# Second layer's product turned back into three PSUM banks, and unread matmuls moved

## The chip, the cores and the metric

The kernel runs on one core of one Trainium2 chip. The metric is the device time of one execution in microseconds (us), as the median of several runs; a lower number is better. All data is float32, and a float32 matmul of TensorE (PE) appears in the trace as two passes, each with a weight load of its own (engine PEld). The other engines are VectorE (DVE), ScalarE (ACT), GpSimd (POOL) and SyncE (SP), which here only issues transfers.

## The reference

The input `x` has the shape (1, 128, 128, 32). Four layers follow each other, and each adds its result to `x`. Cut to what matters, with weights, biases and masks named `w`, `b` and `m`:

```python
x = x + L0(gn(x)); x = x + L1(gn(x)); x = x + L2(gn(x)); x = x + L3(gn(x))

def layer(x):                                  # the common form
    z = layernorm(x)                           # over the 32 channels
    left  = (z @ w1 + b1) * m * sigmoid(z @ w2 + b2)
    right = (z @ w3 + b3) * m * sigmoid(z @ w4 + b4)
    t = einsum('bikc,bjkc->bijc', left, right) # one 128x128x128 product per channel
    L0:  (layernorm(t) @ wv + bv) * sigmoid(z @ wg + bg)
    L1:  t + sigmoid(t @ og + b) * (layernorm(t) @ op + bias)
    L2:  (layernorm(t) * sigmoid(z @ wg)) @ wo
    L3:  sigmoid(z @ wg) * (layernorm(t) @ wo)
```

`gn` normalises each channel over all positions. The second layer (L1 here, `l == 1` in the code) is the only one whose output gate is computed from the product `t` itself and that adds `t` to the result.

## The kernel before, in words

Everything stays in SBUF. `xT` holds `x` as 128 partitions (4 groups of 32 channels) by 4096 columns, worked on in eight chunks of 512 columns (`T = 8`). The order of every engine's instructions is the order in which the code writes them; semaphores tie the engines together. A layer has these stages:

- **Norm over all positions.** DVE takes statistics of each chunk of `xT` (L581 for the input, L871 inside a layer's end), joins them (L611, `mv`), and PE averages them over the groups with matmuls of one column (L951 for the mean, L954 for the variance). DVE finds the scale in a chain of tiny instructions and writes the first half chunk of `xg` (L640). Meanwhile PE runs *unread matmuls*, whose results nobody reads: `keep_warm` (L915, 512 columns) and `keep_warm_shortly` (L921, 128 columns). Their number ahead of each layer's norm is `WARM_BEFORE_NORM`.
- **Projections and gating** of eight chunks (L976 to L1004 on PE, L399 to L410 on ACT, L691 on DVE, the mask on POOL, L341, and for two half chunks on DVE, L732).
- **The product**: 32 matmuls into four PSUM banks (L1062), copied to SBUF as `product` by ACT (L459) and squared for the second norm (L466). Eight more matmuls sum the last channels (L1069).
- **The second norm's scale**: a chain of small DVE instructions (L792 to L577) that ends in a scale per position; then DVE scales the product chunk by chunk (L862, `z2`).
- **The layer's end**, by chunks: PE transposes the scaled chunk (L1106), ACT copies it (L492), PE projects it (L1115), DVE applies the gate (L891, `y`), POOL adds it to `xT` (L372), DVE takes the statistics for the next layer (L871). DVE adds the last chunk itself (L905).

In the second layer the unscaled product is needed too. PE transposes it chunk by chunk into one PSUM bank, `raw_ps` (bank 6; L1087), ACT copies it out as `prodT` (L480), PE computes the gate from it (L1092) into banks 2 and 3 in turn, ACT applies the sigmoid (L415), and POOL adds `prodT` to `xT` (L368, chunks 0 to 6; DVE adds chunk 7 itself, L897). Five chunks are turned back ahead of the scaled chunks (`RAW_AHEAD = 4`), the others inside the loop. Each transposition waits until the copy of the chunk before it has emptied the bank:

```python
def product_back(t):
    if t >= 1:
        pe.wait_ge(s_prodT, t)
```

The third layer (`GATE_FIRST`) applies its gate ahead of the last projection; there PE runs five gate matmuls (L1034) after the product and then waits for DVE's first scaled chunk.

Of the kernel before, what the change touches and what calls it, by code (L numbers as in the profile page):

```python
# [34 lines left out]
ACT = mybir.ActivationFunctionType  # L35
# [3 lines left out]
N = 128  # L39
# [17 lines left out]
EARLY_GATES = 3  # L57


WARM_BEFORE_NORM, WARM_AFTER_NORM, WARM_BEFORE_Z, WARM_BEFORE_PRODUCT = (7, 4, 5, 4), 2, 1, 1  # L60
RAW_AHEAD = 4
EPS = 1e-5

MASKED = (True, True, True, False)
# [15 lines left out]
def build(nc, x_d, mask_d, const_d, w_in_d, w_out_d, vec_d, bias_d, out_d):  # L80
    with ExitStack() as ctx:
# [83 lines left out]
        last_ps = ps[:, 6:8]  # L165
        shift_ps = ps[:, 0, P * GATE_FIRST.index(True):]
        sum_ps = ps[:, 1, N:2 * N]
        raw_ps = ps[:, 6]

        s_const, s_w_in, s_w_out = sem("s_const"), sem("s_w_in"), sem("s_w_out")  # L170
        s_mask, s_store = sem("s_mask"), sem("s_store")
# [58 lines left out]
        def chunk(a, t):  # L230
            return a[:, CH * t:CH * (t + 1)]
# [144 lines left out]
        def _(act):  # L376
            act.wait_ge(s_set, 2)
            act.activation(warm[:], warm_in[:], ACT.Sigmoid)
            for l in range(LAYERS):
# [32 lines left out]
                def output_gate(t):  # L412
                    act.wait_ge(s_gate_ps, T * l + t + 1)
                    bias = product_gate_bias if GATE_FROM_PRODUCT[l] else 0.0
                    act.activation(chunk(gateT, t), ps[:, gate_banks(l)[t]], ACT.Sigmoid, bias=bias).then_inc(s_gate, 1)  # L415
# [61 lines left out]

                def product_back(t):
                    act.wait_ge(s_pT, t + 1)
                    act.activation(chunk(prodT, t), raw_ps, ACT.Copy).then_inc(s_prodT, 1)  # L480

                def normed_back(t):
                    act.wait_ge(s_z2ps, T * l + t + 1)
# [12 lines left out]
                    act.activation(chunk(y, t), last_ps[:, t % 2], ACT.Copy).then_inc(s_y, 1)  # L496

                if GATE_FROM_PRODUCT[l]:
                    product_back(0)
                    for t in range(RAW_AHEAD):  # L500
                        product_back(t + 1)
                        output_gate(t)
                else:
                    for t in range(early, T):
                        output_gate(t)
# [16 lines left out]
        def _(vector):  # L522
# [85 lines left out]
            for l in range(LAYERS):  # L608
# [267 lines left out]
                for t in range(T):  # L876
                    vector.wait_ge(s_gate, T * l + t + 1)
                    if GATE_FIRST[l]:
                        vector.wait_ge(s_z2T, T * l + t + 1)
                        if t >= 2:  # L880
                            vector.wait_ge(s_last, t - 1)
                        vector.tensor_tensor(u[:, t % 2], normed_bank(l, t), chunk(gateT, t), ALU.mult).then_inc(s_u, 1)
                    else:
                        vector.wait_ge(s_out, outs(l) + t + 1)
                        if GATE_FROM_PRODUCT[l]:

                            if t < T - 1:
                                vector.wait_ge(s_xp, t + 1)
                            else:
                                vector.wait_ge(s_xp_last, 1)  # L890
                        vector.scalar_tensor_tensor(chunk(y, t), out_ps[:, t % 2], out_shift[:, l:l + 1], chunk(gateT, t),  # L891
                                                    ALU.add, ALU.mult).then_inc(s_y, 1)
                    if t + at_once < T - POOL_NORMS[l]:
                        norm_product(t + at_once)
                    if t == T - 2 and GATE_FROM_PRODUCT[l]:
                        vector.wait_ge(s_prodT, T)
                        vector.tensor_tensor(chunk(xT, T - 1), chunk(xT, T - 1), chunk(prodT, T - 1),  # L897
                                             ALU.add).then_inc(s_xp_last, 1)
                    if t >= lag:
                        statistics(t - lag)  # L900
# [10 lines left out]
        def _(pe):  # L911
# [6 lines left out]
            def keep_warm_shortly(n):  # L918

                for _ in range(n):  # L920
                    pe.matmul(pos_ps[:, 0, 0:N], xT[:, 0:P], xT[:, 0:N], start=True, stop=True)  # L921
# [24 lines left out]
            for l in range(LAYERS):  # L946
# [7 lines left out]
                pe.matmul(norm_ps[:, 1, 0:1], average, mv[:, 1:2], start=True, stop=True).then_inc(s_gvar, 1)  # L954
                if l == 0:
                    input_biases([0])
                    keep_warm_shortly(5)
                else:
                    keep_warm(WARM_AFTER_NORM, pos_ps[:, 0])

# [69 lines left out]
                def project_gate(t):  # L1030
                    if t == 0:
                        pe.wait_ge(s_wgate, l + 1)
                    weights = w_gate[:, l].rearrange("p g c -> p (g c)")
                    pe.matmul(gate_bank(t), weights, chunk(zT, t), start=True, stop=True).then_inc(s_gate_ps, 1)  # L1034
# [40 lines left out]
                if not GATE_FROM_PRODUCT[l]:  # L1075
                    for t in range(early, T):
                        project_gate(t)


                pe.wait_ge(s_prodsb, 2 * NB * (l + 1))  # L1080

                def product_back(t):
                    if t >= 1:
                        pe.wait_ge(s_prodT, t)
                    for b in range(BL):
                        i0 = IC * t + G * b
                        last = pe.transpose(raw_ps[:, N * b:N * (b + 1)], product[:, i0:i0 + G], ident)  # L1087
                    last.then_inc(s_pT, 1)

                def product_gate(t):  # L1090
# [31 lines left out]
                    pe.matmul(last_ps[:, t % 2], w_out[:, l].rearrange("p g c -> p (g c)"), u[:, t % 2], start=True, stop=True).then_inc(s_last, 1)  # L1122

                if GATE_FROM_PRODUCT[l]:
                    product_back(0)
                    for t in range(RAW_AHEAD):
                        product_back(t + 1)
                        product_gate(t)
                ahead = 4 if GATE_FIRST[l] else 2
                for t in range(ahead):  # L1130
                    normed_back(t)
# [61 lines left out]
```

## Time and profile before

| | us |
|---|---|
| median of 3 runs (299.85 to 300.22) | 300.19 |
| the profiled execution | 299.54 |
| its span, first to last instruction | 297.7 |
| PE busy in it | 269.7 (91%) |
| DVE busy | 242.1 (81%) |
| ACT busy | 180.8 (61%) |
| POOL busy | 139.7 (47%) |

The profiled execution took 1.84 us more than its span, before the first and after the last instruction. Busy shares are means over stages that have different limits, so a change in one stage is read from the rows of that stage: which wait ended last there. In timeline rows the first number is the start in us from the span's start, the second the length; `xN` counts instructions (for PE passes, two per float32 matmul), and the bracket tells how long the engine had been idle and what released it. A stretch's matmul count is thus twice the code's count, except for transposes, which take one pass.

### The profile page before, as it was taken

The numbers are of one execution on the slowest core, as the hardware profiler recorded it, in microseconds if no ns is written. First come the engines' busy times: TensorE is split into PE (matmuls) and PEld (weight loads), VectorE is DVE, ScalarE is ACT, GpSimd is POOL, SyncE is SP. The second block draws the span as 40 slices with busy tenths as digits, with TensorE's granted clock in tenths as the row PEclk, the third lists the DMA queues.
The fourth block names the chain that finished last, engine by engine and source line by source line (L and its number), as shares of the span: only waits on it lengthen the run. The fifth ranks groups of instructions, "written<-read, shape, count | busy, mean of one in ns | idle before, by whom it ended". The sixth has DMA issues, their size and how long they took to land.

```text
span 297.7 us, 4882 instructions
## 1 busy us (share of the span) xinstructions
PE 269.7 (91%) x1630; PEld 186.8 (63%) x1630; DVE 242.1 (81%) x744; ACT 180.8 (61%) x317; POOL 139.7 (47%) x125
## 2 busy tenths in 40 slices
PE   4999889999988997799999899899799899899894
PEld 2576676785555786684654678659354477669451
DVE  4589997698969997588687899857998799945964
ACT  1078656775336875487631697559592678669541
POOL 0114877437900569277590047836885000005385
PEclk9999999999999999999999999999999999999999
DMA  7500000000000000000000000000000000000015
GB/s 231 203 1 2 0 2 1 2 0 1 0 2 0 0 4 0 3 0 0 0 2 0 1 2 0 2 0 2 1 1 0 0 3 0 2 0 2 0 71 211
DMA packets 3049, 5.62 MB, mean 19 GB/s; under 512 B 465, under 2 KB 593, under 8 KB 3026
## 3 DMA queue, kind: packets, MB, share of 16 engines
q1 hardware_dynamic: 3026, 5.33, 5.0%
q8 instruction: 13, 0.21, 0.3%
q14 instruction: 10, 0.08, 0.1%
HBM read 3.23 MB, written 2.10 MB: 18 GB/s over the span
## 4 chain that ended last, share of the span: by engine, by line
PE 43%; DVE 41%; ACT 9%; issue 4%; DMA 1%; DVEq 0%
PE ps L1004 9%; DVE operands L691 7%; PE ps L1062 6%; PE ps L1115 6%; DVE rs L649 5%; DVE zp L684 4%; PE ps L915 4%; PE ps L976 3%; PE ps L1034 3%; PE ps L988 3%; ACT product L459 2%; DVE bn L871 2%; PE ps L1092 2%; ACT sq L466 2%; PE ps L1106 2%
## 5 line engine op out<-in xcount | busy, mean ns | idle before, releaser
L341 POOL TENSOR_TENSOR operands<-operands,mask 128x512 f32<-128x512 f32 x42 | 53.5, 1287 | 56.2 <-DVE operands L691 38.4
L1004 PE MATMUL ps<-w_operand,zT 64*128 64x256 f32 x512 | 66.1, 391 | 1.6 <-DVE operands L691 0.6
L1004 PEld LDWEIGHTS ps<-w_operand,zT 64*128 64x128 f32 x512 | 48.6, 186 | 12.7 <-issue 9.7
L691 DVE TENSOR_TENSOR operands<-ps,sig 128x512 f32<-128x512 f32 x64 | 42.9, 685 | 8.9 <-ACT sig L410 8.6
L410 ACT ACTIVATE sig<-ps 128x512 f32<-128x512 f32 x64 | 38.1, 596 | 19.3 <-PE ps L1004 19.2
L386 ACT ACTIVATE xg<-xT,gbias,gscale 128x512 f32<-128x512 f32 (+1 forms) x32 | 24.6, 780 | 35.2 <-DVE gbias L637 35.2
L372 POOL TENSOR_TENSOR xT<-xT,operands 128x512 f32<-128x512 f32 x28 | 35.8, 1285 | 3.9 <-DVE operands L891 2.6
L976 PE MATMUL ps<-const,xg 128*128 128x128 f32 x256 | 35.6, 285 | 2.1 <-ACT xg L386 1.1
L976 PEld LDWEIGHTS ps<-const,xg 128*128 128x128 f32 x256 | 30.7, 191 | 10.9 <-issue 4.3
L915 PE MATMUL ps<-xT 128*128 128x512 f32 x60 | 30.3, 641 | 4.0 <-DMA xT<-in_x 4.0
L1062 PEld LDWEIGHTS ps<-operands 128*128 128x128 f32 x256 | 29.0, 192 | 5.7 <-issue 5.2
L1062 PE MATMUL ps<-operands 128*128 128x128 f32 x256 | 29.5, 276 | 2.8 <-DVE operands L732 2.8
L349 POOL TENSOR_TENSOR sig<-sq 128x512 f32<-128x512 f32 x4 | 5.1, 1272 | 55.4 <-ACT sq L466 55.4
L403 ACT ACTIVATE zT<-ps,inv_c 128x512 f32<-128x512 f32 x32 | 21.9, 685 | 10.6 <-PE ps L988 10.5
L988 PE MATMUL ps<-const,zp 128*128 128x128 f32 x128 | 21.0, 285 | 7.6 <-DVE zp L684 5.2
L1106 PEld LDWEIGHTS ps<-const,operands 128*128 128x128 f32 x128 | 15.3, 141 | 18.3 <-issue 15.9
L891 DVE SCALAR_TENSOR_TENSOR operands<-ps,out_shift,gateT 128x512 f32<-128x512 f32 x24 | 18.0, 749 | 10.1 <-PE ps L1115 5.5
L1115 PE MATMUL ps<-zp,w_out 128*128 128x512 f32 x48 | 24.6, 605 | 0.7 <-ACT zp L492 0.7
L459 ACT ACTIVATE product<-ps 128x512 f32<-128x512 f32 x32 | 21.6, 674 | 5.8 <-PE ps L1062 5.8
L988 PEld LDWEIGHTS ps<-const,zp 128*128 128x128 f32 x128 | 13.5, 141 | 16.7 <-DVE zp L684 9.8
L492 ACT ACTIVATE zp<-ps 128x512 f32<-128x512 f32 x24 | 14.1, 597 | 15.0 <-PE ps L1106 15.0
L1034 PE MATMUL ps<-zT,w_gate 128*128 128x512 f32 x48 | 22.8, 608 | 0.0
(127 smaller groups left out, 458.0 us busy)
## 6 DMA issues: line engine op xcount, KB each, us to landing
xT<-in_x SPq DMA_DIRECT2D x8, 256.0 KB, 4.2
out<-xT SPq DMA_DIRECT2D x8, 256.0 KB, 2.0
w_in_raw<-in_w_in SPq DMA_DIRECT2D x1, 320.0 KB, 5.4
w_out_raw<-in_w_out SPq DMA_DIRECT2D x1, 320.0 KB, 5.8
const<-in_const SPq DMA_DIRECT2D x1, 259.0 KB
mask<-in_mask SPq DMA_DIRECT2D x1, 192.0 KB, 5.5
vec<-in_vec SPq DMA_DIRECT2D x1, 10.5 KB
bias_row<-in_bias SPq DMA_DIRECT2D x1, 2.5 KB
```

The costliest lines, as they stand in the source:

```text
L341: pool.tensor_tensor(half, half, m, ALU.mult).then_inc(s_masked, 1)
L372: pool.tensor_tensor(chunk(xT, t), chunk(xT, t), chunk(y, t), ALU.add).then_inc(s_xnew, 1)
L410: act.activation(sig[:, h].rearrange("p b (o k) -> p b o k", k=G), half_of(h, 1), ACT.Sigmoid).then_inc(s_sig, 1)
L459: act.activation(product[:, :, CB * b:CB * (b + 1)], bank.rearrange("p c i -> p i c"), ACT.Copy).then_inc(s_prodsb, 1)
L691: vector.tensor_tensor(to, half_of(h, 0), sig[:, h].rearrange("p b (o g) -> p b o g", g=G), ALU.mult).then_inc(s_op, 1)
L915: pe.matmul(bank, xT[:, 0:P], chunk(xT, 0), start=True, stop=True)
L976: last = pe.matmul(to, xg[:, p % 2, s], centre, start=True, stop=True)
L988: last = pe.transpose(zt_ps[:, N * b:N * (b + 1)], zp[:, p % 2, G * b:G * (b + 1)], ident)
L1004: last = pe.matmul(to, z, w_operand[own, l], start=True, stop=True)
L1034: pe.matmul(gate_bank(t), weights, chunk(zT, t), start=True, stop=True).then_inc(s_gate_ps, 1)
L1062: last = pe.matmul(in_ps[:, b % 4, N * c:N * (c + 1)], operands[:, C + ch], operands[:, ch], start=True, stop=True)
L1115: pe.matmul(out_ps[:, t % 2], w_out[:, l].rearrange("p g c -> p (g c)"), z2T[:, t % 2], start=True, stop=True).then_inc(s_out, 1)
```

## The change

Six edits, all in the order of work:

1. Ahead of the first layer's norm there are 5 unread matmuls of 512 columns in place of 7, and after its variance 4 short ones in place of 5.
2. In the second layer the unscaled product is turned back into banks 6, 4 and 5 in turn; three chunks are transposed at once (`RAW_AT_ONCE = 3`), before the first gate matmul, and chunks 3 and 4 after the first and second gate. Chunks 5 to 7 use bank 6 as before. ACT's order follows.
3. In the second layer PE's wait ahead of the first of these transposes asks for one signal less: for the last copy of the product and no longer for the last square.
4. DVE adds the product's last chunk to `xT` after gating chunk 4 (`t == T - 4`), in place of after chunk 6.
5. In the third layer one unread matmul of 512 columns into bank 4 stands between the five gate matmuls and the transposes of the scaled chunks, behind a wait for all signals of the product's copies.
6. The banks' names: `raw_ps` becomes the tuple `raw_banks`.

In the diff the pieces stand in the order constants, ACT, DVE, PE; PE's loop over `RAW_AT_ONCE` changes as ACT's does, with `product_gate` for `output_gate`, and is left out.

```diff
-WARM_BEFORE_NORM, WARM_AFTER_NORM, WARM_BEFORE_Z, WARM_BEFORE_PRODUCT = (7, 4, 5, 4), 2, 1, 1
-RAW_AHEAD = 4
+WARM_BEFORE_NORM, WARM_AFTER_NORM, WARM_BEFORE_Z, WARM_BEFORE_PRODUCT = (5, 4, 5, 4), 2, 1, 1
+RAW_AHEAD, RAW_AT_ONCE = 4, 3
...
-        raw_ps = ps[:, 6]
+        raw_banks = (6, 4, 5, 6, 4, 6, 6, 6)
...
                 def product_back(t):
                     act.wait_ge(s_pT, t + 1)
-                    act.activation(chunk(prodT, t), raw_ps, ACT.Copy).then_inc(s_prodT, 1)
+                    act.activation(chunk(prodT, t), ps[:, raw_banks[t]], ACT.Copy).then_inc(s_prodT, 1)
...
                 if GATE_FROM_PRODUCT[l]:
-                    product_back(0)
+                    for t in range(RAW_AT_ONCE):
+                        product_back(t)
                     for t in range(RAW_AHEAD):
-                        product_back(t + 1)
                         output_gate(t)
+                        if t + RAW_AT_ONCE <= RAW_AHEAD:
+                            product_back(t + RAW_AT_ONCE)
...
-                    if t == T - 2 and GATE_FROM_PRODUCT[l]:
+                    if t == T - 4 and GATE_FROM_PRODUCT[l]:
                         vector.wait_ge(s_prodT, T)
...
                 if l == 0:
                     input_biases([0])
-                    keep_warm_shortly(5)
+                    keep_warm_shortly(4)
...
-                pe.wait_ge(s_prodsb, 2 * NB * (l + 1))
+                if GATE_FIRST[l]:
+                    pe.wait_ge(s_prodsb, 2 * NB * (l + 1))
+                    keep_warm(1, in_ps[:, 0])
+                pe.wait_ge(s_prodsb, 2 * NB * (l + 1) - (1 if GATE_FROM_PRODUCT[l] else 0))
                 def product_back(t):
-                    if t >= 1:
-                        pe.wait_ge(s_prodT, t)
+                    before = [k for k in range(t) if raw_banks[k] == raw_banks[t]]
+                    if before:
+                        pe.wait_ge(s_prodT, before[-1] + 1)
+                    to = ps[:, raw_banks[t]]
```

Line numbers in the changed kernel are 2 higher up to L969 and 8 higher from the transposes of the product on. On PE in the second layer, between the product's sums and the first projection, the order was this (L1087 transposes the unscaled product, L1092 is the gate, L1106 transposes the scaled chunks, L1115 projects):

```order
L1069 MATMUL ps<-operands 128x128 x8
L1087 MATMUL ps<-const,product 128x128 x8
L1092 MATMUL ps<-operands,w_product_gate 128x512
L1087 MATMUL ps<-const,product 128x128 x4
L1092 MATMUL ps<-operands,w_product_gate 128x512
L1087 MATMUL ps<-const,product 128x128 x4
L1092 MATMUL ps<-operands,w_product_gate 128x512
L1087 MATMUL ps<-const,product 128x128 x4
L1092 MATMUL ps<-operands,w_product_gate 128x512
L1106 MATMUL ps<-const,operands 128x128 x8
L1115 MATMUL ps<-zp,w_out 128x512
```

and on PE in the changed kernel at the same place (L1095, L1100, L1114 and L1123 in the same roles):

```order
L1071 MATMUL ps<-operands 128x128 x8
L1095 MATMUL ps<-const,product 128x128 x12
L1100 MATMUL ps<-operands,w_product_gate 128x512
L1095 MATMUL ps<-const,product 128x128 x4
L1100 MATMUL ps<-operands,w_product_gate 128x512
L1095 MATMUL ps<-const,product 128x128 x4
L1100 MATMUL ps<-operands,w_product_gate 128x512 x2
L1114 MATMUL ps<-const,operands 128x128 x8
L1123 MATMUL ps<-zp,w_out 128x512
```

The third chunk's transposes moved ahead of the first gate, the fourth's and fifth's each one gate earlier, and the third and fourth gate now follow each other.

On DVE at the second layer's end, from gating chunk 6 on, the order was this (L891 gates, L897 adds the product's last chunk, L871 takes statistics, L905 adds the last chunk of `y`):

```order
L891 SCALAR_TENSOR_TENSOR operands<-ps,out_shift,gateT 128x512
L897 TENSOR_TENSOR xT<-xT,operands 128x512
L871 BN_STATS bn<-xT 128x6
L891 SCALAR_TENSOR_TENSOR operands<-ps,out_shift,gateT 128x512
L871 BN_STATS bn<-xT 128x6
L905 TENSOR_TENSOR xT<-xT,operands 128x512
```

and on DVE in the changed kernel, from gating chunk 4 on:

```order
L893 SCALAR_TENSOR_TENSOR operands<-ps,out_shift,gateT 128x512
L899 TENSOR_TENSOR xT<-xT,operands 128x512
L873 BN_STATS bn<-xT 128x6
L893 SCALAR_TENSOR_TENSOR operands<-ps,out_shift,gateT 128x512
L873 BN_STATS bn<-xT 128x6
L893 SCALAR_TENSOR_TENSOR operands<-ps,out_shift,gateT 128x512
```

The addition moved two gated chunks earlier; the number and kinds of DVE's instructions are the same.

## Rows read from the trace of the kernel before

**Rows 1.** The page: chain that ended last, by engine; granted clock in 40 slices

```profile
PE 43%; DVE 41%; ACT 9%; issue 4%; DMA 1%; DVEq 0%
...
PEclk9999999999999999999999999999999999999999
```

**Rows 2.** Timeline, first layer's norm: start, length, engine, line, operation, idle before

```profile
3.95 8.53 PE L915 MATMUL ps<-xT 128*128 128x512 f32 x14 [3.95 <-DMA xT<-in_x]
...
7.53 0.34 PEld L915 LDWEIGHTS ps<-xT 128*128 128x128 f32 x1 [0.52 <-issue]
...
8.38 0.27 PEld L915 LDWEIGHTS ps<-xT 128*128 128x128 f32 x1 [0.52 <-issue]
...
10.18 0.19 PEld L915 LDWEIGHTS ps<-xT 128*128 128x128 f32 x1 [0.24 <-issue]
10.42 0.37 DVE L611 BATCH_NORM_AGGREGATE mv<-bn 128x2 f32<-128x48 f32 x1
10.61 0.19 PEld L915 LDWEIGHTS ps<-xT 128*128 128x128 f32 x1 [0.24 <-issue]
10.71 0.10 DVE L586 SCALAR_TENSOR_TENSOR shift<-vec 128x4 f32<-128x4 f32 x1
...
12.32 0.28 PE L951 MATMUL ps<-mv,const 128*128 128x1 f32 x2
...
12.64 0.16 DVE L615 TENSOR_TENSOR gdev<-mv,ps 128x1 f32<-128x1 f32 x1 [1.77 <-PE ps L951]
...
15.62 1.86 PEld L976 LDWEIGHTS ps<-const,xg 128*128 128x128 f32 x16 [0.27 <-DVE xg L640]
```

**Rows 3.** Windows: stretch, its length, busy us (count) by engine, PEclk, DMA

```profile
15.62:22.34 6.72, 6.44 (x44) 5.38 (x45) 5.46 (x25) 5.25 (x10) 1.35 (x2) 1.00 0.00 1
...
212.40:214.10 1.70, 0.01 (x1) 0.00 (x0) 1.70 (x10) 0.60 (x1) 1.70 (x3) 1.00 0.00 0
```

**Rows 4.** Timeline, the third layer's norm, where PE waits for DVE

```profile
159.18 0.37 DVE L611 BATCH_NORM_AGGREGATE mv<-bn 128x2 f32<-128x48 f32 x1
...
159.61 0.38 PE L951 MATMUL ps<-mv,const 128*128 128x1 f32 x2 [0.31 <-DVE mv L611]
...
160.03 0.15 DVE L615 TENSOR_TENSOR gdev<-mv,ps 128x1 f32<-128x1 f32 x1 [0.47 <-PE ps L951]
```

**Rows 5.** Timeline, second layer, from the product's end to the first projection

```profile
132.15 0.66 PE L1087 MATMUL ps<-const,product 128*128 128x128 f32 x4
...
132.85 0.60 ACT L480 ACTIVATE operands<-ps 128x512 f32<-128x512 f32 x1 [0.75 <-PE ps L1087]
...
133.50 0.66 PE L1087 MATMUL ps<-const,product 128*128 128x128 f32 x4 [0.69 <-ACT operands L480]
...
137.25 3.07 DVE L862 TENSOR_TENSOR operands<-product,ps 128x512 f32<-128x512 f32 x5
...
138.12 1.02 PE L1092 MATMUL ps<-operands,w_product_gate 128*128 128x512 f32 x2
...
139.18 0.69 ACT L415 ACTIVATE gateT<-ps,vec 128x512 f32<-128x512 f32 x1 [0.17 <-PE ps L1092]
139.76 1.08 ACT L492 ACTIVATE zp<-ps 128x512 f32<-128x512 f32 x2
140.41 0.30 PEld L1115 LDWEIGHTS ps<-zp,w_out 128*128 128x128 f32 x2 [0.63 <-ACT zp L492]
```

**Rows 6.** Timeline, second layer's end: DVE's and POOL's last additions

```profile
151.56 0.75 DVE L891 SCALAR_TENSOR_TENSOR operands<-ps,out_shift,gateT 128x512 f32<-128x512 f32 x1 [0.80 <-ACT gateT L415]
...
152.39 4.24 POOL L372 TENSOR_TENSOR xT<-xT,operands 128x512 f32<-128x512 f32 x3 [0.32 <-DVE operands L891]
...
154.82 0.69 DVE L897 TENSOR_TENSOR xT<-xT,operands 128x512 f32<-128x512 f32 x1
```

**Rows 7.** Timeline, second layer's masks: POOL and DVE on two SBUF operands at once

```profile
121.00 1.29 POOL L341 TENSOR_TENSOR operands<-operands,mask 128x512 f32<-128x512 f32 x1 [1.37 <-DVE operands L691]
...
121.82 1.02 DVE L732 TENSOR_TENSOR operands<-operands,mask 128x512 f32<-128x512 f32 x1
```

More of the change, by code:

```diff
@@ L1077, in _ @@
                         project_gate(t)
-                pe.wait_ge(s_prodsb, 2 * NB * (l + 1))
+                if GATE_FIRST[l]:
+                    pe.wait_ge(s_prodsb, 2 * NB * (l + 1))
+                    keep_warm(1, in_ps[:, 0])
+                pe.wait_ge(s_prodsb, 2 * NB * (l + 1) - (1 if GATE_FROM_PRODUCT[l] else 0))
                 def product_back(t):
-                    if t >= 1:
-                        pe.wait_ge(s_prodT, t)
+                    before = [k for k in range(t) if raw_banks[k] == raw_banks[t]]
+                    if before:
+                        pe.wait_ge(s_prodT, before[-1] + 1)
+                    to = ps[:, raw_banks[t]]
                     for b in range(BL):
                         i0 = IC * t + G * b
-                        last = pe.transpose(raw_ps[:, N * b:N * (b + 1)], product[:, i0:i0 + G], ident)
+                        last = pe.transpose(to[:, N * b:N * (b + 1)], product[:, i0:i0 + G], ident)
                     last.then_inc(s_pT, 1)
@@ L1124, in _ @@
                 if GATE_FROM_PRODUCT[l]:
-                    product_back(0)
+                    for t in range(RAW_AT_ONCE):
+                        product_back(t)
                     for t in range(RAW_AHEAD):
-                        product_back(t + 1)
                         product_gate(t)
+                        if t + RAW_AT_ONCE <= RAW_AHEAD:
+                            product_back(t + RAW_AT_ONCE)
                 ahead = 4 if GATE_FIRST[l] else 2
```

## The prediction

> **What bounds the kernel now.** I read the page's chain first: PE and DVE hold it in nearly equal shares, ACT a tenth [rows 1]. So no engine is the bound as such, and each edit has to be read at its own place: who was waited for there. I then read the timelines of the three places.
>
> At the first layer's norm PE is late. Its seven unread matmuls (14 passes) begin when the first chunk lands at 3.95 and hold PE until 12.32, while DVE has the joined statistics at 10.42 + 0.37 = 10.79 [rows 2]. DVE then sits idle for 1.77 until the mean comes back. The passes are 0.85 apart up to 8.38 (8.38 - 7.53) and 0.43 apart later (10.61 - 10.18). The granted clock reads full (2.4 GHz) in every slice [rows 1], but a pitch that halves is what 1.2 and then 2.4 GHz would give, so here I trust the pitch.
>
> In the second layer, between the product and the first projection, PE and ACT alternate over one bank: transposes at 132.15, copy at 132.85, next transposes only at 133.50, with 0.69 of idle ended by that copy [rows 5]. DVE meanwhile finishes the norm's scale and starts scaling at 137.25. The last gate of this stretch starts at 138.12, so PE reaches the scaled chunks after they are ready.
>
> In the third layer PE idles between the gates and the scaled chunks: 1.70 us with 0.01 busy [rows 3].
>
> **The change part by part.** All sums are made on the profiled execution (299.54, span 297.7); the median is 0.65 above it, and I carry the difference over.
>
> *Fewer unread matmuls at the start.* Two matmuls are four passes at the later pitch: 4 x 0.43 = 1.71. PE is then free at 12.32 - 1.71 = 10.61, before `mv` at 10.79, so DVE becomes the limit. How PE answers when it waits shows in the third layer: `mv` ready at 159.18 + 0.37 = 159.55, mean matmul at 159.61, DVE goes on at 160.03, 0.48 after `mv` [rows 4]. Here that gives 10.79 + 0.48 = 11.27 in place of 12.64: **1.37 gained**. Everything behind it hangs on this chain. PE also waits there for the constants; DVE needed them too and used them at 10.71 without idling [rows 2], so they had landed. Bounds: 1.71, if `mv` is ready earlier or the pitch halves later in other runs; 0, if a transfer that the unread matmuls hid is late. I take 1.37.
>
> *One short unread matmul fewer after the variance.* PE's first weight load behind them waits 0.27 for DVE's half chunk [rows 2]. They are covered by DVE's chain: 0, and without that cover at most two short passes.
>
> *Three banks in the second layer.* A pass of 512 columns takes 0.43, so a gate (two passes) takes 0.86 and four transposes of 128 columns (one pass) 0.43. The first transposes start at 132.15 as now, since the product's sums hold PE until then; the dropped signal could save the 0.2 that the last square takes, and nothing waits for that in the end (below). Twelve transposes end at 133.44; the first copy (132.85 + 0.60) lets the first gate start at 133.50, as the row of 133.50 shows. From there no wait ends late: copies two and three follow the first directly, and bank 6 is free again by then. Four gates and two groups of transposes take 4 x 0.86 + 2 x 0.43 = 4.30, until 137.80. The last gate starts at 136.94 in place of 138.12. The scaled chunk is ready at 137.25 plus its share of the five, some 0.65: 137.90. So DVE now arrives last, by 0.1. Its transposes start at 137.96 and ACT can copy them 0.70 later (132.85 - 132.15), at 138.66; ACT's sigmoid in front starts 1.06 after the last gate (139.18 - 138.12), at 138.00, and frees ACT 0.58 later (139.76 - 139.18). So the copy starts at about 138.7, not 139.76, and the projection 0.65 behind it: **1.06 gained**. It can hardly be more, as DVE's chain does not move; it can be 0 if PE and ACT lose the interleaving. The loop behind has the same instructions, and shifts. POOL's first additions of `prodT` come earlier and have nothing to wait for; the later ones follow the loop.
>
> *DVE's last addition of the product, two chunks earlier.* From 151.56 on DVE has no idle until the next norm, so moving an instruction inside that stretch gains **0**. It has a price: chunk 5's gated result comes up to 0.6 later, PE's last projection needs the output bank that this frees, and the unread matmuls ahead of the third layer's norm stand behind it. PE has 0.31 to spare there [rows 4], so the loss lies between 0 and 0.3; I take 0.05. The addition also meets POOL. Where DVE met POOL with two SBUF operands on both sides, DVE's instruction, issued at 121.82, ended at 122.84, 0.55 after POOL's (121.00 + 1.29): it waited for POOL [rows 7]. In its new place it would start at 152.23, and POOL's next addition starts at 152.39 [rows 6], as POOL waits for the same gated chunk. DVE comes first by 0.16, and POOL waits, as it does now.
>
> The Trainium skill (SBUF — State Buffer, section "Who interferes with whom") has it that a DVE instruction with two SBUF inputs and a GpSimd one that reads SBUF exclude each other for a whole instruction, and that the one issued first wins. The trace agrees [rows 7]; by that rule the order of these two is a matter of 0.16.
>
> *The unread matmul in the third layer.* It needs 0.86 of PE in an idle of 1.70 [rows 3], behind signals that came long before: 0. If that cover were gone it would cost 0.86; it could gain only if the clock fell in this pause, and no row shows that.
>
> Sum: 1.37 + 1.06 - 0.05 = 2.38, so 297.2 for an execution like the profiled one and 300.19 - 2.38 = **297.8** for the median.
>
> **The rivals.**
>
> *Slower: the clock.* The unread matmuls keep PE busy; with four passes fewer the pace could fall back to half in the pauses of the first norm and stay there until the dense projections. From 15.62 to 22.34 PE is busy 6.44 of 6.72 us [rows 3]; at half pace these passes need 6.44 more, less the 0.28 of idle: about 6.2. That gives 297.8 + 6.2 = 304.0, and it decides from 2.38 + 0.6 = 3.0 on, half of that stretch. For it: the pitch shows that PE starts slow. Against it: the pitch halves at 8.4, two us before the shorter run ends, and in the third layer PE's 1.7 us of pause cost nothing. Chance 0.04.
>
> *Slower: transposes do not hold the clock.* Twelve transposes now stand in a row. If the pace halved through them until the first projection, 5.6 us of work (1.3 + 4.3) would take 11.2, and the copy would come at about 144, 4.5 later than now: 300.19 - 1.37 + 4.5 = 303.3. Against it: sixteen transposes follow the third layer's pause with the clock column at full. Chance 0.01. The Trainium skill (TensorE: Matmul & The Clock Gate, "Part 4: PE-mode transpose") holds that transposes do not count as busy time for the clock; no row here shows the clock falling for it.
>
> *Only the start pays.* DVE falls behind POOL in the moved addition (its wait is then up to a POOL addition, 1.29 [rows 7], in a stretch without slack), or the three banks only move PE's wait: 300.19 - 1.37 + 0 to 0.3 = 298.8 to 299.1. Chance 0.11.
>
> *Only the second layer pays*, because a transfer and not PE is last at the first norm: 300.19 - 1.0 = 299.2. Chance 0.07.
>
> *The edits do nothing,* both waits being replaced: 300.2. Chance 0.02.
>
> *More than forecast*: the start gives its 1.71 and the third layer's pause something besides: 297.0 to 297.3. Chance 0.05.
>
> **How the numbers follow.** The forecast has the remaining 0.70, with a range of its own of 297.3 to 298.4 (the start between 1.0 and 1.71). Down to 297.0 and up to 299.1 the range takes in the case above the forecast and the one in which only the start pays; outside are some 0.15. 0.2% is 0.6 us, about what a measurement of this kernel can tell from no change. Faster (below 299.6): 0.70 + 0.11 + 0.07 + 0.05, less a little for a worse mixture, 0.92; within: 0.03; slower: 0.05.
>
> **What would show it.** At the first norm PE's mean matmul should start some 0.06 after `mv` and DVE's idle fall from 1.77 to about 0.4; if PE idles there for a transfer, the start is misjudged. In the second layer the transposes should come as twelve in a row, PE should have no idle from the first gate on, and its first scaled transposes should wait for DVE, with DVE's scaling at the same distance from the product as now. At that layer's end DVE should be dense, its moved addition short (about 0.6), and the mean matmul of the third layer within 0.1 of `mv`. The third layer should keep its length. Passes 0.85 apart anywhere behind 9 us would make the prediction wrong.

## The result, and the profile after

| | before | changed |
|---|---|---|
| median, first comparison (6 executions each) | 300.14 | 297.60 |
| ratio, with its 95% interval | | 0.9933 (0.9913 to 0.9953) |
| median, second comparison (31 and 10) | 299.79 | 297.94 |
| ratio, with its 95% interval | | 0.9958 (0.9933 to 0.9982) |
| profiled execution | 299.54 | 297.61 |
| its span | 297.7 | 295.8 |

The changed kernel is faster by about 2 us, 0.4 to 0.7%. The forecast was 297.8. The profiled execution became 1.93 us shorter, where the sum had 2.38. The second comparison's interval is wide because single executions of the changed kernel lie at 299 to 300.6; the experiments show what goes with that. A ratio weighs all executions and is not the quotient of the two medians; one execution of the one-bank kernel further down, at 303.79 us, was in a slower state of the chip and is left out of its ratio.

The page of the changed kernel (span; busy time by engine; the chain that ended last, by engine):

```profile
span 295.8 us, 4874 instructions
...
PE 268.9 (91%) x1626; PEld 186.4 (63%) x1626; DVE 242.1 (82%) x744; ACT 180.9 (61%) x317; POOL 139.5 (47%) x125
...
DVE 43%; PE 38%; ACT 11%; issue 4%; DMA 2%; SPq 1%; DVEq 0%
```

PE's share of the chain fell from 43% [rows 1] to 38%, and DVE's rose by two points: where PE was late, DVE now is.

The timeline of the first layer's norm in the changed kernel, beside [rows 2] (start, length, engine, line, operation, idle before):

```profile
10.07 0.19 PEld L917 LDWEIGHTS ps<-xT 128*128 128x128 f32 x1 [0.24 <-issue]
10.82 0.37 DVE L613 BATCH_NORM_AGGREGATE mv<-bn 128x2 f32<-128x48 f32 x1
...
11.34 0.35 PE L953 MATMUL ps<-mv,const 128*128 128x1 f32 x2 [0.24 <-DVE mv L613]
...
11.73 0.15 DVE L617 TENSOR_TENSOR gdev<-mv,ps 128x1 f32<-128x1 f32 x1 [0.47 <-PE ps L953]
11.78 1.40 POOL L299 TENSOR_TENSOR w_in<-w_in_raw,vec 128x160 f32<-128x160 f32 x2 [10.78 <-DMA w_in_raw<-in_w_in]
11.92 0.33 DVE L619 SCALAR_TENSOR_TENSOR mv<-gdev,mv 128x1 f32<-128x1 f32 x1
...
14.82 1.86 PEld L978 LDWEIGHTS ps<-const,xg 128*128 128x128 f32 x16 [0.50 <-DVE xg L642]
```

PE now waits for DVE's joined statistics (0.24 of idle ended by `mv`), and DVE's idle ahead of the mean fell from 1.77 to 0.47. The first centring matmuls start at 14.82 in place of 15.62: 0.80 gained, not 1.37. Of the missing 0.57, 0.40 is `mv` itself (11.19 here, 10.79 there: the chunks landed later), 0.06 the answer to it (0.54, not 0.48), and 0.11 is new: the variance instruction L619 takes 0.33 beside POOL's scaling of the weights, where L617, the same instruction before, took 0.22.

The second layer in the changed kernel, beside [rows 5]:

```profile
131.22 1.47 PE L1095 MATMUL ps<-const,product 128*128 128x128 f32 x12
...
131.86 1.58 ACT L480 ACTIVATE operands<-ps 128x512 f32<-128x512 f32 x3 [0.53 <-PE ps L1095]
...
132.53 1.10 PE L1100 MATMUL ps<-operands,w_product_gate 128*128 128x512 f32 x2
...
136.48 3.07 DVE L864 TENSOR_TENSOR operands<-product,ps 128x512 f32<-128x512 f32 x5
137.13 0.69 ACT L415 ACTIVATE gateT<-ps,vec 128x512 f32<-128x512 f32 x1 [0.17 <-PE ps L1100]
137.21 0.42 PEld L1114 LDWEIGHTS ps<-const,operands 128*128 128x128 f32 x4 [0.95 <-DVE operands L864]
...
137.91 1.20 ACT L492 ACTIVATE zp<-ps 128x512 f32<-128x512 f32 x2
138.56 0.30 PEld L1123 LDWEIGHTS ps<-zp,w_out 128*128 128x128 f32 x2 [0.33 <-ACT zp L492]
```

Everything here is 0.77 earlier through the start; DVE's scaling shows it (137.25 to 136.48). The twelve transposes run in a row, the three copies follow each other, and the transposes of the scaled chunks now wait for DVE (L864). Of the first transposes' 0.93 (132.15 to 131.22) 0.16 is more than the start explains and goes with the dropped signal; that signal was not tried alone, but the weight load ahead of the scaled chunks waits 0.95 for DVE, so 0.16 more in front would have been covered. The first projection moved from 140.41 to 138.56, 1.85, of which 1.08 is this layer's own. Forecast: 1.06.

The end of that layer in the changed kernel, beside [rows 6] and [rows 4]:

```profile
149.71 0.75 DVE L893 SCALAR_TENSOR_TENSOR operands<-ps,out_shift,gateT 128x512 f32<-128x512 f32 x1 [0.80 <-ACT gateT L415]
...
150.38 0.68 DVE L899 TENSOR_TENSOR xT<-xT,operands 128x512 f32<-128x512 f32 x1
150.54 1.65 POOL L372 TENSOR_TENSOR xT<-xT,operands 128x512 f32<-128x512 f32 x1 [0.32 <-DVE operands L893]
...
152.46 1.10 PE L1123 MATMUL ps<-zp,w_out 128*128 128x512 f32 x2 [0.25 <-DVE operands L893]
...
157.24 0.37 DVE L613 BATCH_NORM_AGGREGATE mv<-bn 128x2 f32<-128x48 f32 x1
157.66 0.30 PEld L953 LDWEIGHTS ps<-mv,const 128*128 128x128 f32 x2 [0.64 <-DVE mv L613]
```

The moved addition starts 0.16 ahead of POOL's and runs freely, and POOL takes 1.65. The last projection waits 0.25 for chunk 5's result, as forecast, and PE still reaches the mean only just behind `mv`.

### The profile page after: what moved, and what is told of

It reads as the page before. It is cut to its first block, busy times and chain, and to the rows that moved or that the text cites. A ratio compares the mean times of both kernels' runs of the same rounds, so it can differ in the third digit from the quotient of the medians.

```text
span 295.8 us, 4874 instructions
## 1 busy us (share of the span) xinstructions
PE 268.9 (91%) x1626; PEld 186.4 (63%) x1626; DVE 242.1 (82%) x744; ACT 180.9 (61%) x317; POOL 139.5 (47%) x125
## 4 chain that ended last, share of the span: by engine, by line
DVE 43%; PE 38%; ACT 11%; issue 4%; DMA 2%; SPq 1%; DVEq 0%
PE ps L1006 9%; DVE operands L693 7%; PE ps L1123 6%; DVE rs L651 5%; DVE zp L686 4%; ACT product L459 4%; PE ps L1064 4%; ACT sq L466 3%; PE ps L978 3%; PE ps L1036 3%; PE ps L990 3%; PE ps L917 3%; PE ps L1114 3%; DMA xT<-in_x 2%; DVE operands L893 2%
## 5 line engine op out<-in xcount | busy, mean ns | idle before, releaser
L1114 PEld LDWEIGHTS ps<-const,operands 128*128 128x128 f32 x128 | 15.2, 141 | 18.0 <-issue 14.4
L1123 PE MATMUL ps<-zp,w_out 128*128 128x512 f32 x48 | 24.8, 605 | 0.7 <-ACT zp L492 0.3
```

What stands on the lines that cost most here:

```text
L1123: pe.matmul(out_ps[:, t % 2], w_out[:, l].rearrange("p g c -> p (g c)"), z2T[:, t % 2], start=True, stop=True).then_inc(s_out, 1)
```

## The experiments

Two things are read from each kernel: the times of all its executions, and the stages of its profile. Stage lengths, as differences of starts in the timelines, separate the parts better than the totals:

| profile of | `mv` ready | `mv` to the scale's last instruction (L637) | L637 to first product | second layer: product to joined statistics | last: joined statistics to last work |
|---|---|---|---|---|---|
| before | 10.79 | 4.09 | 39.02 | 36.19 | 66.17 |
| changed | 11.19 | 2.89 | 39.04 | 35.02 | 66.17 |
| changed, second profile | 11.23 | 2.88 | 39.05 | 35.02 | 66.16 |
| start only | 11.03 | 3.01 | 39.06 | 36.19 | 66.15 |
| banks only | 11.59 | 2.93 | 39.00 | 35.11 | 66.16 |
| addition moved only | 11.03 | 4.13 | 39.06 | 36.10 | 66.16 |
| third layer only | 11.64 | 3.81 | 38.98 | 36.20 | 66.15 |
| two at once | 11.40 | 2.89 | 40.19 | 35.26 | 66.16 |
| one bank | 11.30 | 2.89 | 39.02 | 36.74 | 66.15 |
| weights on ACT | 11.89 | 2.78 | 40.20 | 35.02 | 66.16 |
| 3 unread matmuls | 10.65 | 2.91 | 40.06 | 35.02 | 67.86 |
| none | 11.61 | 3.38 | 40.66 | 35.02 | 67.86 |
| one long, one short | 11.48 | 2.90 | 39.01 | 35.02 | 66.17 |
| long, with ACT | 11.26 | 2.79 | 40.25 | 35.02 | 67.86 |

(Each is the difference of two rows' starts, for lines 2 to 8 higher where the kernel has the change; `mv` is the end of its instruction; the last column ends with the last instruction of a computing engine.)

The third column shows what the start is worth, and that it differs from execution to execution. With seven unread matmuls it is 4.09, 2.93, 4.13 and 3.81 (mean 3.74), with five and four short ones 2.88 to 3.01 (mean 2.91): 0.83 on average. In the banks-only execution, which still has seven, PE was hardly late. Its passes were 0.43 apart from 8.10 on (from 8.89 in the kernel before), `mv` came 0.80 later, and DVE's idle ahead of the mean was 0.61, not 1.77:

```profile
12.28 0.15 DVE L617 TENSOR_TENSOR gdev<-mv,ps 128x1 f32<-128x1 f32 x1 [0.61 <-PE ps L953]
```

**The start alone.** The kernel before with edit 1:

```diff
-WARM_BEFORE_NORM, ... = (7, 4, 5, 4), 2, 1, 1
+WARM_BEFORE_NORM, ... = (5, 4, 5, 4), 2, 1, 1
...
-                    keep_warm_shortly(5)
+                    keep_warm_shortly(4)
```

> The kernel before with only the start changed: 5 unread matmuls of 512 columns in place of 7, and 4 short ones in place of 5. Theory (PE was late for the mean, by the passes of two matmuls): the mean matmul starts within 0.3 us of the joined statistics, the first centring matmul comes 0.8 to 1.4 us earlier than in the kernel before, and the time falls by that, to about 298.9 us (0.996). Rival (the whole gain of the change is in the second layer): 300.1, unchanged. Rival (clock): passes 0.85 us apart somewhere behind 9 us, time above 300.1.

In its profile the mean matmul starts 0.15 behind `mv` (11.18, `mv` at 11.03) and the first centring matmul at 14.77, 0.85 earlier than before. But the times hardly move: median 299.25 of 12 against 299.62 of 35, ratio 0.9997 (0.9978 to 1.0016). A part of the reason shows in the mean granted clock of each execution. In the profiles a mean of 0.997 to 1.000 goes with a clock that is full while PE works (a fall in the last 1 to 2 us, while the output is stored, takes it to 0.997); I count 0.996, of which there is no profile, with these. Of the 12 executions six lie at 0.993 or below, with 299.17 to 301.27 us; the other six have a median of 299.07, against 299.51 of 26 such executions of the kernel before (the other nine of that kernel: 300.11). Even these are only 0.44 apart, about half of the 0.85: as the table shows, PE is not late by the same amount in each execution of the kernel before. The start's gain is shown by the stages; its times do not resolve it.

**The banks alone.** Edits 2, 3 and 6, without the moved addition and the unread matmuls:

```diff
-        raw_ps = ps[:, 6]
+        raw_banks = (6, 4, 5, 6, 4, 6, 6, 6)
...
+                    for t in range(RAW_AT_ONCE):
+                        product_back(t)
```

> The kernel before with only the second layer's three banks, its new order and the dropped signal; DVE's addition of the product's last chunk stays behind chunk 6, no unread matmul is changed. Theory: from the product's first matmul to the first projection 16.35 us in place of 17.4, all of it kept to the end: about 299.1 us (0.9965). Rival (PE's wait is only moved, to DVE's last stretch or to POOL's additions, since DVE is dense from gating chunk 4 on): 299.8 to 300.2.

Median 298.61, ratio 0.997 (0.9955 to 0.9986); the second layer takes 35.11 in place of 36.19. The theory holds to 0.03 us, and nothing of the 1.08 is given back behind it.

**The moved addition alone.**

```diff
-                    if t == T - 2 and GATE_FROM_PRODUCT[l]:
+                    if t == T - 4 and GATE_FROM_PRODUCT[l]:
```

> The kernel before with only DVE's addition of the product's last chunk moved from behind chunk 6 to behind chunk 4. Theory: no change in time (within 0.1 us of 300.1), since DVE is dense there; in the trace POOL's addition of chunk 4 takes about 1.65 us and the one of chunk 6 about 1.25. Rival (the moved addition meets POOL's and is shut out): DVE's addition takes 1.0 to 1.6 us and the time is 300.5 to 301. Rival (it helps, as POOL's last addition ends earlier relative to DVE's): 299.7 to 300.

Median 299.59 of 12, ratio 1.0001 (0.9984 to 1.0018); the second layer takes 36.10, 0.09 less. No loss, and a gain that only the stages show. In the trace the moved addition stands ahead of POOL's by 0.17 and takes 0.68, POOL's takes 1.64; behind it a gating and a statistics instruction follow each other every 1.25 us, ahead of its old place every 1.30. Two such pairs more now lie behind it, which is the 0.09 within rounding; why the pairs are closer there, no run shows.

**The third layer's unread matmul alone.**

```diff
+                if GATE_FIRST[l]:
+                    pe.wait_ge(s_prodsb, 2 * NB * (l + 1))
+                    keep_warm(1, in_ps[:, 0])
```

> The kernel before with only the unread matmul between the third layer's gates and its scaled chunks. Theory: no change in time (within 0.1 us of 300.1): it lies in 1.7 us in which PE waits for DVE, and the transposes behind it start when DVE's first scaled chunk is ready, as before. Rival (the clock falls in that pause in some executions): 0.3 us or more faster, and fewer or lower granted clocks in the kernel before. Rival (it delays the transposes): up to 0.9 us slower.

Median 299.87, ratio 1.0003 (0.9984 to 1.0021); the third layer's stages agree with those before to 0.01. No gain and no loss.

**The changed kernel again**, beside the next three:

> The changed kernel itself, once more, in the same stretch of runs as the three below. If the gains add up (start about 0.95 us, second layer 1.08, moved addition 0.09, third layer 0, as the profiles of the parts show): about 2.1 us under the kernel before, ratio 0.993. If the start's gain is lost in most executions, as the timed start-only kernel suggests: about 1.2 to 1.6 us, ratio 0.995 to 0.996.

Median 297.94, ratio 0.9958 (0.9933 to 0.9982), between the two. Six of ten executions lie at a clock of 0.997 or more, with a median of 297.65; the other four at 298.79, 299.15, 299.30 and 300.60. So the gain is near 2.1 us where the clock holds (297.65 against 299.78, 26 of 31 executions of the kernel before), and a good part of it is lost where it does not.

**Order and banks apart.** The changed kernel with three banks and the old order, and with one bank and the new order:

```diff
-RAW_AHEAD, RAW_AT_ONCE = 4, 3
+RAW_AHEAD, RAW_AT_ONCE = 4, 2
```

> The changed kernel with RAW_AT_ONCE = 2, which gives back the order of the kernel before on PE and ACT, with three banks. Theory (the banks free PE from ACT's copies; the order matters only for the first gate's wait): PE's last gate ahead of the scaled chunks ends 0.3 to 0.45 us later than in the changed kernel, so the first projection comes 0.3 us later; time 0.3 us above the changed kernel. Rival (the order is what counts, not the banks): the first projection as late as in the kernel before, 1.05 us later. Rival (DVE alone sets the end): no difference.

```diff
-        raw_banks = (6, 4, 5, 6, 4, 6, 6, 6)
+        raw_banks = (6, 6, 6, 6, 6, 6, 6, 6)
```

> The changed kernel with all chunks turned back into bank 6, in the new order (three chunks ahead of the first gate). Theory (it is the banks that free PE): three transposes and copies now alternate before any gate, with PE idle; the last gate ends some 1.7 us later than in the changed kernel, so the second layer is 1.5 to 1.8 us longer and the kernel some 0.5 us slower than with the old order on one bank. Rival (the order is what counts): within 0.3 us of the changed kernel.

The second layer takes 35.26 with the old order on three banks (0.24 more than changed; expected 0.3) and 36.74 with the new order on one bank (1.72 more; expected 1.5 to 1.8). In times: 297.88, ratio 0.9944 (0.9927 to 0.9961), and 299.37, ratio 0.9986 (0.9971 to 1.0002). The old order on one bank, with the addition moved and without the dropped signal, is 36.10 (the moved addition alone). So three banks are worth 0.84 in the old order and 1.72 in the new one; the new order is worth 0.24 on three banks and costs 0.64 on one. The banks carry the gain. The times do not resolve the order's 0.24: 297.88 is level with the changed kernel's 297.94. The timeline of the one-bank kernel shows the old alternation, PE idle until each copy has emptied the bank:

```profile
131.88 0.60 ACT L480 ACTIVATE operands<-ps 128x512 f32<-128x512 f32 x1 [0.53 <-PE ps L1095]
132.53 0.66 PE L1095 MATMUL ps<-const,product 128*128 128x128 f32 x4 [0.69 <-ACT operands L480]
...
133.88 0.66 PE L1095 MATMUL ps<-const,product 128*128 128x128 f32 x4 [0.69 <-ACT operands L480]
```

The profiled execution of the old order on three banks was one with a mean clock of 0.994, and its windows show where the clock fell (stretch, length, busy PE, PEld, DVE, ACT, POOL with counts, clock, DMA):

```profile
14.00:15.00 1.00, 0.87 (x7) 0.58 (x5) 0.85 (x7) 0.52 (x2) 0.00 (x0) 0.72 0.00 0
15.00:16.00 1.00, 0.97 (x4) 0.98 (x5) 0.20 (x1) 0.78 (x2) 0.61 (x1) 0.50 0.00 0
16.00:17.00 1.00, 1.00 (x7) 1.00 (x6) 0.30 (x1) 0.38 (x1) 0.00 (x0) 0.50 0.00 0
17.00:18.00 1.00, 1.00 (x7) 1.00 (x7) 0.54 (x2) 0.86 (x2) 0.00 (x0) 0.58 0.00 0
```

The clock is at half (1.2 GHz) in the first layer's centring matmuls, right behind the thin work of the norm. The stage from the first scale to the first product takes 40.19, 1.15 more than in an execution whose clock holds. That is the price of this fall, and it is more than the 0.80 that the start gains; the kernel with the weights on ACT (40.20) shows the same.

**POOL out of DVE's way.** Weights scaled by ACT in place of POOL:

```diff
-            times_g(first)
-            times_g(others)
...
+            for l in range(LAYERS):
+                act.activation(w_in[:, l], w_in_raw[:, l], ACT.Identity, scale=g_in[:, l:l + 1]).then_inc(s_w_g, 1)
```

> The changed kernel with the input weights' scaling (L299, two POOL instructions of 1.4 us together) done by ACT, which idles until the norm's scale is there. In the profiles the variance instruction of DVE (two SBUF operands) takes 0.22 us where POOL is idle and 0.33 to 0.69 where it falls beside L299. Theory (DVE waits there for POOL): it takes 0.22 again and the first centring matmul comes 0.1 to 0.5 us earlier behind the joined statistics; time 0.1 to 0.4 us under the changed kernel. Rival (the longer duration has another cause, or the bias chain behind it is last): no difference in time.

Its timeline:

```profile
12.38 1.39 ACT L380 ACTIVATE w_in<-w_in_raw,vec 128x160 f32<-128x160 f32 x4 [10.14 <-DMA w_in_raw<-in_w_in]
...
12.62 0.22 DVE L621 SCALAR_TENSOR_TENSOR mv<-gdev,mv 128x1 f32<-128x1 f32 x1
```

The variance instruction takes 0.22 again with POOL's scaling out of the way, and `mv` to the scale's last instruction is 0.11 shorter (11.89 to 14.67, against 11.19 to 14.08). In time that is lost in the noise: median 298.10, ratio 0.996 (0.9939 to 0.9982), with five of 12 executions at 0.994 or below.

**Can long passes hold the clock?** One long and one short unread matmul in place of four short ones, alone and together with the weights on ACT:

```diff
-                    keep_warm_shortly(4)
+                    keep_warm(1, pos_ps[:, 0])
+                    keep_warm_shortly(1)
```

> The changed kernel with one unread matmul of 512 columns and one short one behind the first norm's variance, in place of 4 short ones: the same 1.1 us of PE, but in long passes. In some executions of the changed kernel and its variants (clock 0.994 over the span; 12 of 38) TensorE's clock is at half for three to four us around 14 to 18 us, in the first layer's centring matmuls, and those executions take 1.2 to 1.5 us more. Theory (the thin work of the first norm lets the clock fall; long passes hold it): executions at 0.994 or below become rare (none to two of twelve), median about 297.6, mean 0.3 to 0.4 us below the changed kernel's. Rival (the fall comes from the pause ahead of the mean, or at random): as many as before, a third.

> The long unread matmul and the input weights' scaling on ACT together, on the changed kernel. Theory: as with the long unread matmul alone (executions at 0.994 or below rare), and 0.1 us from DVE's variance instruction no longer beside POOL's: median about 297.5, ratio about 0.992. Rival: no fewer falls, median 297.9 to 298.1 as with the weights on ACT alone.

The theory fell. Executions at 0.994 or below did not become rare: eight of 12 and nine of 12, with medians of 298.92 and 299.94, ratios 0.9969 (0.9948 to 0.999) and 0.999 (0.9964 to 1.0015). The changed kernel had five of 16. Two things limit what this says. These two kernels and the two below ran on chip 2, the changed kernel's ten and the other experiments on chip 4; the kernel before had nine of 31 below 0.996 on chip 2 and 14 of 66 on chip 4, so the chip alone is not shown to make such a difference, but the changed kernel was not run on chip 2. And the mean clock tells that an execution had a fall, not where. In the profiles one fall takes about 0.006 off the mean: 0.994 with one in the first layer (two at once, weights on ACT), 0.991 with one in the last layer and one at the very end (none), 0.985 with one in each of both layers and one at the end (long with ACT, and three). So long passes did not help, and how often the first layer itself fell with them is not known.

**Fewer unread matmuls ahead of the norm.** Three and none in place of five:

```diff
-WARM_BEFORE_NORM, ... = (5, 4, 5, 4), 2, 1, 1
+WARM_BEFORE_NORM, ... = (3, 4, 5, 4), 2, 1, 1
```

> The changed kernel with 3 unread matmuls ahead of the first norm in place of 5 (six passes, done by about 9 us, two us before the joined statistics). Theory (the statistics set the time, and the clock falls when PE rests): no gain, and the clock falls in the first layer in more than half of the executions (0.994 or below): median 298.5 to 299.2. Rival (the unread matmuls past the fifth pass do nothing): 297.6 to 298, falls in a third as with 5.

> The changed kernel without unread matmuls ahead of the first norm. Theory: PE works the norm and the centring matmuls at half pace (passes of 128 columns 0.2 us and more apart up to 18 us or later), the first projections come 1.3 to 3 us later than in the changed kernel's undisturbed executions: 299 to 300.6, about the time of the kernel before. Rival (the pace there does not matter, since DVE's chain is the limit): 297.6 to 298.

With three, all 12 executions lie at 0.989 or below: median 300.65, slower than the kernel before (ratio 1.0031, 1.001 to 1.0051). With none: 301.39, ratio 1.005 (1.0029 to 1.0072). In the profile of the kernel with three the clock falls twice, in the first layer and in the last one:

```profile
13.00:14.00 1.00, 1.00 (x5) 1.00 (x6) 0.82 (x7) 0.26 (x1) 0.00 (x0) 0.50 0.00 0
14.00:15.00 1.00, 1.00 (x7) 1.00 (x7) 0.47 (x2) 1.00 (x2) 0.46 (x1) 0.50 0.00 0
...
283.00:284.00 1.00, 1.00 (x3) 0.41 (x2) 0.09 (x1) 0.00 (x0) 0.00 (x0) 0.50 0.00 0
284.00:285.00 1.00, 1.00 (x5) 0.78 (x4) 0.67 (x1) 0.31 (x1) 0.26 (x1) 0.50 0.00 0
```

The second fall costs 1.69 (67.86 in the last column of the table, not 66.17). The expectation for three had the fall in the first layer, which the profile shows, and missed the one in the last layer; the median lies 1.45 above its range. The one for none had 299 to 300.6 and missed for the same reason: its first layer is longer by 1.62 (40.66), as expected, and its last one by 1.69, which was not.

Over all executions, those with a mean clock below 0.996:

| unread matmuls ahead of the first norm | executions | below 0.996 |
|---|---|---|
| 7 (before, banks, moved addition, third layer) | 133 | 31 (23%) |
| 5, with 4 short ones (changed, start, two at once, one bank, ACT) | 62 | 21 (34%) |
| 5, with one long and one short | 24 | 17 (71%) |
| 3 | 12 | 12 |
| none | 8 | 6 |

The last three rows are from chip 2 alone. Four executions with seven or with five and four short ones lie about as low as the profiles with two falls: at 0.985 and 0.986, in the changed, the start-only, the banks-only and the ACT kernel, at 300.23 to 301.27 us. So two falls in one execution may not be a matter of few unread matmuls; no profile caught such an execution.

## Why the prediction was right or wrong

- *The time and the direction*: 297.8 was forecast, 297.60 and 297.94 were measured. The forecast by parts is better seen in the profiles: 2.38 for the sum, 1.93 found. That the time itself came so near is in part luck: the stages give 0.80, 1.08 and 0.09, together 1.97, while the medians of the two comparisons are 2.54 and 1.85 apart.
- *Fewer unread matmuls at the start* is the step that missed. The mechanism was right, PE was late and now waits for `mv`, but the term was sized 1.37 and measured 0.80 in the changed kernel and 0.85 alone. It took PE's lateness from one execution, and that one was among the latest: DVE's idle ahead of the mean is 1.77 there, and 1.81, 1.02 and 0.61 in the other three profiles with seven unread matmuls. One side of it is the moment of `mv`: over 14 profiles it is ready between 10.65 and 11.89, and 10.79 is the second earliest. The other is the moment from which the passes are 0.43 apart. The bounds have "1.71, if `mv` is ready earlier or the pitch halves later in other runs; 0, if a transfer that the unread matmuls hid is late"; that the pitch can halve earlier, as in the banks-only execution, they do not have. The sum also left out that DVE's variance instruction can meet POOL's scaling of the weights: L617 ran after it in the kernel before, the earlier one runs beside it (0.11). That is chance too: in the third-layer kernel, with seven unread matmuls, the same L617 met it and took 0.69.
- *The slower rival, the clock*, had 0.04 and one size, 6.2 us. Two profiles (two at once, weights on ACT) show it at the place it named, but the size and the odds were wrong: the fall is short, it costs about 1.15 us, and it comes in some executions. With five unread matmuls about a third of the executions have a fall somewhere, with seven about a fourth; these shares are too near each other to call the difference shown. With three all of 12 have one, against nine of 31 of the kernel before on the same chip, so the number ahead of the norm matters. The argument that two us of full pace would be reserve enough did not hold in those two profiles.
- *Three banks*: forecast 1.06, measured 1.08, by the forecast's own path: DVE's first scaled chunk arrives last, PE has no idle in front, the loop behind only shifts. The two-by-two with order and banks bears out the working, as 0.24 and 1.72 came where 0.3 and 1.5 to 1.8 were expected.
- *The moved addition*: forecast a loss of 0.05, measured a gain of 0.09, which the forecast had no term for; its sign was missed, within what the times can tell. DVE is dense, as said; that it beats POOL by 0.16 came out to the hundredth. By the rule of the Trainium skill (SBUF — State Buffer, "Who interferes with whom") the one that issues first wins; the trace agrees in its new place (DVE first: DVE 0.68, POOL 1.65 in place of about 1.27) and at the variance instruction (POOL first: DVE 0.33 or 0.69 in place of 0.22).
- *The third layer's unread matmul* and *the short one*: nothing, as forecast. No profile shows the clock falling in the third layer with it or without it.
- *Transposes and the clock*: with twelve in a row (1.47 us) the second layer kept its full clock in all eight profiles that have them, and a length of 35.02 (35.11 without the moved addition). By the Trainium skill (TensorE: Matmul & The Clock Gate, "Part 4: PE-mode transpose"), transposes do not count as busy time for the clock in the way that matmuls do; here they did not bring a fall. A longer row was not tried. Where the last layer falls (none), eight transposes and a pause of 1.46 us stand just ahead of the fall; the same stand there in the profiles without one, and no run tells which of the two matters.

What stays open: why the clock falls behind the first norm in one execution and not in the next, where it falls in the kernel before (no profile of it caught one), and what would hold it there. Also open is whether the fall in the last layer belongs to the start or to the chip: all three profiles that show it are from chip 2, and no profile of the changed kernel was taken beside them. An unread matmul in the last layer's pause, as the third layer has, was not tried. None of the kernels tried is clearly faster than the changed one.

## What to carry to other kernels

Where two engines pass a single PSUM bank back and forth, count the bank's turns: a second and third bank gave 1.08 us here (the rows of the kernel before had given 1.06), up to the point where the next engine (here DVE's scale) came last. Unread matmuls on the critical path can be trimmed to the wait behind them, but size that wait from several executions and read the clock of each one, since trimming too far (three in place of five) made the kernel slower than before. A profile's stage lengths settled gains of 0.1 us that twelve timed executions could not, where the stage has the same length in every profile; the start, which hangs on transfers and on the pitch, needs several profiles.

## What the runs showed of the hardware

The granted-clock column reads 1.00 from the first instruction on, also where the passes are at half pace: in the kernel without unread matmuls ahead of the norm the windows show full clock, yet PE needs 4 us for 18 short passes (the kernel before does 29 in the same stretch, in 3.64 us of work):

```profile
14.00:18.00 4.00, 4.00 (x18) 3.67 (x18) 1.68 (x11) 1.46 (x3) 0.61 (x1) 1.00 0.00 0
18.00:22.00 4.00, 3.72 (x25) 2.97 (x24) 3.21 (x18) 3.10 (x6) 0.00 (x0) 1.00 0.00 0
```

So before the clock's first recorded change the pitch of the passes tells more than the column. And a fall can come at the other end of the kernel, far from the edit: with three or no unread matmuls, and with the long pass and the weights on ACT, the last layer, whose instructions are the same, lost 1.69 us behind its pause ahead of the scaled chunks. None of the profiles with five or seven and short passes shows that; the chips differ too, so the start is not shown to be its cause.
